# A tile of its own for the last unit's results, and earlier and redistributed moves into `w_in`, in a frequency-domain mixer on eight cores

## The edit

The last unit's results go to a new tile `wf_last` (2 KB per partition), so VectorE's copies no longer wait for unit 13's moves. GpSimd issues the moves of units 0 to 13 alone, and unit 13's wait for half of unit 15's products in place of unit 14's landed `move_y`. Unit 14's two moves are issued by SyncE and by ScalarE, one each, ahead of unit 15's, and count on a semaphore of their own that `last_step` waits for. The transfers are the same in number and size.

```diff
--- before.py
+++ after.py
@@ -979,6 +979,7 @@
 
         z_in = [sb(f"z_in{i}", [128, UNIT_TILES, NIMG * CH]) for i in range(2)]
         fwd = [sb(f"fwd{i}", [128, UNIT_TILES, 128]) for i in range(2)]
+        wf_last = sb("wf_last", [128, UNIT_TILES, NIMG * CH])
 
         inv = sb("inv", [128, 2, 64])
         turn = sb("turn", [NROW, 2, NA])
@@ -1016,6 +1017,7 @@
         out_pairs = d["out"].rearrange("(q i) c h w -> q (i c) (h w)", i=2)
         y_tail = [sem(f"y_tail{q}") for q in range(NPAIR)]
         tail_moved = [sem(f"tail_moved{q}") for q in range(NPAIR)]
+        last_but_one_moved = sem("last_but_one_moved")
         block = own.enter_context(nc.Block())
 
         def wait_saved(eng, *chunk):
@@ -1055,7 +1057,7 @@
 
             pair = slice(2 * CH * q, 2 * CH * q + 2 * CH)
             wait_saved(eng, "inv", NUNIT - 1, q)
-            eng.dma_start(w_in[tile_rows(NUNIT - 1, t), :, pair], wf[(NUNIT - 1) % 2][:, t, pair]
+            eng.dma_start(w_in[tile_rows(NUNIT - 1, t), :, pair], wf_last[:, t, pair]
                           ).then_inc(tail_moved[q], 16)
 
         @block.sync
@@ -1083,6 +1085,8 @@
                 if u >= 1:
                     move_y(sp, u - 1, range(NIMG))
             move_y(sp, NUNIT - 1, (0, 2))
+            wait_saved(sp, "inv", NUNIT - 2, 0)
+            move_w(sp, NUNIT - 2, 0, last_but_one_moved)
             for q in range(NPAIR):
                 move_last_w(sp, q, 0)
             for q in range(NPAIR):
@@ -1114,11 +1118,11 @@
 
             pool.wait_ge(keep["first_stored"], 16 * NTOK)
             pool.wait_ge(rest_stored, 16 * (NTOK - SPLIT_FROM))
-            for u in range(NUNIT - 1):
+            for u in range(NUNIT - 2):
                 wait_saved(pool, "inv", u, 0)
                 if u == NUNIT - 3:
 
-                    pool.wait_ge(y_moved[(u + 1) % 2], 16 * NIMG * ((u + 1) // 2 + 1))
+                    wait_mixed(pool, NUNIT - 1, 0)
                 for t in range(UNIT_TILES):
                     move_w(pool, u, t, w_moved[u % 2])
 
@@ -1199,8 +1203,9 @@
             def last_step(q, c, bank):
                 if (q, c) == (0, 0):
                     pe.wait_ge(last_built, 3 * NMASK)
-                    pe.wait_ge(w_moved[0], 16 * UNIT_TILES * (NUNIT // 2))
-                    pe.wait_ge(w_moved[1], 16 * UNIT_TILES * (NUNIT // 2 - 1))
+                    for moved in w_moved:
+                        pe.wait_ge(moved, 16 * UNIT_TILES * (NUNIT // 2 - 1))
+                    pe.wait_ge(last_but_one_moved, 16 * UNIT_TILES)
                 if c == 0:
                     pe.wait_ge(tail_moved[q], 16 * UNIT_TILES)
                 for j in range(ACH):
@@ -1288,9 +1293,7 @@
                     y = bank[:, 0:ACH * NB].rearrange("p (a b) -> p b a", a=ACH)
                     nc.vector.tensor_tensor(v, y, v, ALU.add).then_inc(saved[name], 1)
                 elif u == NUNIT - 1:
-                    if k == 0:
-                        eng.wait_ge(w_moved[u % 2], 16 * UNIT_TILES * (u // 2))
-                    copy(wf[u % 2][:, :, 2 * CH * k:2 * CH * k + 2 * CH],
+                    copy(wf_last[:, :, 2 * CH * k:2 * CH * k + 2 * CH],
                          bank[:, 0:256].rearrange("p (t n) -> p t n", t=UNIT_TILES)).then_inc(saved[name], 1)
                 else:
                     if u >= 2:
@@ -1301,6 +1304,8 @@
         def _(act):
             saver(act, "act", lambda dst, src: nc.scalar.activation(dst, src, ACT.Copy))
             move_y(act, NUNIT - 1, (1, 3))
+            wait_saved(act, "inv", NUNIT - 2, 0)
+            move_w(act, NUNIT - 2, 1, last_but_one_moved)
             for q in range(NPAIR):
                 move_last_w(act, q, 1)
```

## What the kernel has to compute

```python
x = x + _L0_conv_ref(_ln_c(x), ...)       # layer norm over channels, binary 3x3 convolution, batch norm, residual
t = _to_tokens(x)                         # [32, 3136 tokens, 64 channels]
t = t + _L0_ffn_ref(_ln_t(t), ...)
x = _from_tokens(t, x)

def _stu_conv(phi, u, n):                 # n = 4096
    Vf = jnp.fft.rfft(phi, n=n, axis=0)
    Uf_p = jnp.fft.rfft(u, n=n, axis=1)
    U_plus = jnp.fft.irfft(Vf[None, :, :, None] * Uf_p[:, :, None, :], n=n, axis=1)[:, :sl]
    ...                                   # U_minus the same, with alternating signs

def _compute_spectral(u, sigma, phi, Mpp, Mpm):
    U_plus, U_minus = _stu_conv(phi, u, PADDED_SL)
    s = sigma ** SIGMA_POW
    out = jnp.einsum('btkd,k,kde->bte', U_plus, s, Mpp)
    out = out + jnp.einsum('btkd,k,kde->bte', U_minus, s, Mpm)
    return out

def _stu(u, sigma, phi, Mu, Mpp, Mpm):
    return _compute_spectral(u, sigma, phi, Mpp, Mpm) + _compute_ar_u(Mu, u)
```

## Baseline

| | before |
|---|---|
| time, median of 3 runs | 318.84 us (318.32 to 320.89) |
| profiled execution: its own time / span of the slowest core | 321.03 us / 319.2 us |
| spans of the eight cores | 313.2 to 319.2 us |
| mean granted clock of the eight cores | 0.962 to 0.974 |
| PE busy / VectorE / ScalarE / GpSimd, of the span | 278.9 (87%) / 212.6 (67%) / 179.8 (56%) / 94.4 us (30%) |
| chain that ended last: PE `last_step` (L1208) / DMA `w_in<-wf` | 5% / 3% |

### Profiler output for the unedited kernel

The page is one execution under the profiler, slowest core; times in us unless marked ns, Lnnn a source line. Parts: engine busy times, 40 slices in busy tenths (PEclk is TensorE's granted clock), DMA queues, the critical chain, the costliest instruction groups (busy, mean ns, idle before and its releaser), DMA issues.

```text
span 319.2 us, 9579 instructions; the slowest of 8 cores (313.2 to 319.2 us)
## 1 busy us (share of the span) xinstructions
PE 278.9 (87%) x4069; PEld 217.4 (68%) x4069; DVE 212.6 (67%) x340; ACT 179.8 (56%) x291; POOL 94.4 (30%) x83
## 2 busy tenths in 40 slices
PE   0869895995989889799999999999999999993891
PEld 0436464972487449688887887888888888861891
DVE  1793799688767948666776677676776767731361
ACT  0689987354715547776685667766676666800000
POOL 3600092097572514699011110111101110111000
PEclk9999997899699999999999999999999999999699
DMA  7998450004000096522454344543455343343044
GB/s 150 279 330 319 125 147 2 0 5 110 5 2 0 40 378 181 142 88 84 112 137 130 87 123 121 147 119 92 113 134 146 86 104 88 87 134 81 21 201 201
DMA packets 29596, 38.71 MB, mean 121 GB/s; under 512 B 6800, under 2 KB 25842, under 8 KB 29170
## 3 DMA queue, kind: packets, MB, share of 16 engines
q1 hardware_dynamic: 24682, 33.74, 35.1%
q0 software_dynamic: 4320, 3.98, 5.9%
q10 hardware_dynamic: 552, 0.39, 0.4%
HBM read 16.08 MB, written 8.45 MB: 77 GB/s over the span
## 4 chain that ended last, share of the span: by engine, by line
PE 54%; DMA 4%; issue 1%; ACT 1%; DVE 1%; SPq 1%; POOL 0%; DVEq 0%; POOLq 0%
PE ring L1140 19%; PE mixed L1160 19%; PE x_bank L1134 5%; PE ring L1208 5%; PE ring L1177 4%; DMA w_in<-wf 3%; DMA xn<-xn 1%; PE ring L1195 1%; SPq L1046 1%; ACT hf L1302 0%; ACT packed L1302 0%; DVE xn L1276 0%; POOL w_in L1051 0%; DVE xs L1248 0%; ACT xs L1302 0%
## 5 line engine op out<-in xcount | busy, mean ns | idle before, releaser
L1284 DVE COPY hf<-ring 128x512 f32<-128x512 f32 x125 | 80.5, 684 | 34.3 <-PE ring L1140 34.2
L1302 ACT ACTIVATE hf<-ring 128x512 f32<-128x512 f32 x131 | 71.3, 595 | 50.0 <-PE ring L1140 49.8
L1140 PE MATMUL ring<-v_mov,m_sta 128*128 128x128 f16 x1024 | 69.0, 219 | 1.4 <-PEq L256 1.4
L1160 PE MATMUL mixed<-hf,xs 128*32 128x128 f32 x2046 | 68.7, 276 | 0.0
L1140 PEld LDWEIGHTS ring<-v_mov,m_sta 128*128 128x128 f16 x1024 | 59.1, 98 | 11.4 <-DVE hf L1284 5.8
L1160 PEld LDWEIGHTS mixed<-hf,xs 128*32 128x32 f32 x2046 | 52.1, 109 | 6.7 <-issue 0.6
L1051 POOL DMA_DIRECT2D w_in<-wf x30 | 20.9, 700 | 118.2 <-DVE wf L1298 104.4
L1302 ACT ACTIVATE xs<-x_bank 64x256 f32<-64x256 f32 x62 | 37.7, 608 | 1.8 <-PE x_bank L1134 0.7
L465 PE MATMUL ring_b<-signs_padded,conv_w 128*128 128x448 bf16 x126 | 27.6, 381 | 5.4 <-DVE x L846 5.4
L1276 DVE COPY xn<-mixed 128x512 f32<-128x512 f32 x32 | 22.1, 692 | 8.4 <-PE mixed L1160 8.4
L475 PE MATMUL ring_b<-ident_center,x 128*98 128x128 f32 x128 | 23.3, 350 | 4.7 <-DVE x L846 4.7
(11 more groups left out here) (126 smaller groups left out, 310.4 us busy)
## 6 DMA issues: line engine op xcount, KB each, us to landing
xn<-xn SPq DMA_DIRECT2D x62, 128.0 KB, 2.9
z_in<-signals_scratch SPq DMA_DIRECT2D x32, 128.0 KB, 4.3
w_in<-wf POOLq DMA_DIRECT2D x30, 128.0 KB, 5.0
out_dram<-x SPq DMA_DIRECT2D x2, 1568.0 KB, 5.3
signals_scratch<-w_in SPq DMA_DIRECT2D x6, 512.0 KB, 3.0
w_in<-in_c_fwd SPq DMA_DIRECT2D x4, 512.0 KB, 14.8
fwd<-in_c_both SPq DMA_DIRECT2D x16, 128.0 KB, 4.3
x<-in_x SPq DMA_DIRECT2D x2, 896.0 KB, 9.4
```

The lines of the kernel that those rows point to most:

```text
L1140: mm = nc.tensor.matmul(bank[:, 128 * i:128 * i + 128], m_sta[:, 4 * k + i, :], v_mov[:, 2 * UF * u:2 * UF * u + 2 * UF], start=True, stop ...
L1160: mm = nc.tensor.matmul(out[32 * j:32 * j + 32, s], sta, hf[u % 2][:, f], start=(h == 0), stop=(h == HALVES - 1), tile_position=(0, 32 * j))
L1284: copy(hf[u % 2][:, :, :, 4 * k:4 * k + 4], bank.rearrange("p (e r f) -> p f r e", r=2, f=UF)).then_inc(saved[name], 1)
L1302: saver(act, "act", lambda dst, src: nc.scalar.activation(dst, src, ACT.Copy))
```

## Forecast, written ahead of the run

A chain of transfers ahead of `last_step` was taken to set the end. An earlier start, 3.2 us, plus the clock, 2.2 us, made 5.4; less 0.6 left 4.8 us, hence 314.0 us, range 311.5 to 316.8.

## On the chip

Run time went down by 0.58%.

| | before | after |
|---|---|---|
| time, median of 20 runs each | 319.54 us | 317.76 us |
| ratio after / before, 95% interval | | 0.9942 (0.9918 to 0.9965) |
| profiled execution: its own time / span of the slowest core | 321.03 / 319.2 us | 317.15 / 315.3 us |

The kernel became faster by 0.6%, about 1.8 us; 4.8 us were forecast, and the time lies outside the range.

What follows compares the result with a forecast made beforehand.

Steps and rivals of the forecast that it cites:

- 0.8 had been charged: Before `last_step`: delay allowed for unit 13's and unit 14's moves together, 0.8 us, within a start 3.2 us earlier.
- The chain before: Ahead of `last_step`: unit 13's moves, VectorE's copies, unit 15's moves set its start; removing the first gains 3.2 us.
- 0.5 us for unit 13's moves beside `move_y`: Before `last_step`: 0.5 us added to its start because unit 13's moves now run beside `move_y` of units 14 and 15.
- 0.3 us for unit 14's moves: Before `last_step`: 0.3 us added to its start because unit 14's moves stand ahead of unit 15's in the same two queues.
- The strongest way to a slower end: Before `last_step`: unit 13's moves delay `move_y` of units 14 and 15, unit 14's hold up unit 15's; about 321 us; slower 0.04.
- 2.2 us from the clock: In `last_step`: 4.4 us at half speed cost 2.2 us, saved if the grant stays at 1.00 over a 3 us gap.
- 0.6 us for a core on which it might fall: In `last_step`: 0.6 us taken off the gain since the clock may still fall on some core and the slowest counts.

## Looking back

### Why the gain was a third of the forecast

**The main cause.** The median fell by 1.8 us where 4.8 were forecast. Taking unit 13's moves off the chain worked, but the same moves, issued earlier, and unit 14's, put ahead of unit 15's, cost 2.8 us where 0.8 had been charged, and the granted clock fell all the same where 2.2 us had been counted for its staying up. Counted on each core from the start of unit 15's products, as all starts below (means of eight cores), `last_step` starts at 16.11 us before and 14.75 after; with both sets of moves left out it starts at 11.96.

**The chain before: right.** The forecast had unit 13's moves, the copies behind them and unit 15's moves as what sets the start of `last_step`. With unit 13's and unit 14's moves left out, 16.11 - 11.96 = 4.15 us were gained at the start. Without its 0.8 us for these moves the forecast has 12.5 us from the start of the products on core 4, so this part was even 0.5 us better than forecast. The new tile by itself does not fetch the gain: with GpSimd issuing all moves as before, it brought the start from 16.11 to 15.91 us, as unit 15's moves then ran beside GpSimd's four. That kernel's time, 319.47 us, ratio to before 0.9948 (0.9904 to 0.9991), cannot be told from that of the whole change, 0.9942 (0.9918 to 0.9965).

**0.5 us for unit 13's moves beside `move_y`: too small.** The back transform of unit 15 was taken to start at 7.1 us as before. It started at 8.78 on the mean, on every core, with TensorE waiting 1.8 us for unit 15's `move_y` on core 4. Without unit 13's moves it started at 7.08 on all eight. Once unit 14's moves are out of the way this delay costs 13.85 - 11.96 = 1.9 us. Two of the eight cores before already showed such a delay, with GpSimd's issue at 4.5 and 4.8 us and a second half of the back transform at 10.2 and 11.3 us; core 4, from which the forecast was made, has none.

**0.3 us for unit 14's moves: too small.** They were treated as a short entry in two queues. In fact all moves into `w_in` by SyncE and ScalarE formed one stream of 81 to 86 GB/s at a DMA share of 0.26 to 0.29, and unit 14's 256 KB are 3.0 us of it. Leaving them out brings 14.75 - 13.85 = 0.9 us while `move_y` is late, and 15.33 - 11.96 = 3.4 us when it is not. Unit 13's delay and unit 14's queue lie over each other, so that leaving out unit 13's moves alone gained nothing (15.33 us).

**The strongest way to a slower end: its mechanism was there, its size was not.** The forecast gave the slower end by two delays, unit 13's moves holding up `move_y` and unit 14's moves holding up unit 15's. Both came, except that unit 14's own `move_y` held nothing up (its back transform started at 5.9 to 6.0 us on every core, as before); they ate two thirds of the 4.15 us and did not turn the gain. The early issue of unit 13's moves, which causes the first, is even needed: with these moves waiting for unit 14's landed `move_y` again and the rest of the change kept, the start came at 16.66 us and the kernel took 320.25 us, ratio to before 1.0026 (0.9998 to 1.0055). Where the moves wait so (24 cores of three kernels: before, the new tile alone, and this one), they delay unit 15's `move_y` or not by when they are issued: GpSimd issued at 5.8 to 6.6 us on 17 cores, where nothing was late, and at 4.3 to 4.8 us on seven, where half or all of the back transform started at 9.5 to 12.7 us, later than in the kernel after.

**2.2 us from the clock: wrong.** The forecast took an idle time of 3 us as short enough for the grant most likely to stay at 1.00, and gave no row for it; it kept back 0.6 us for a core on which it might fall. The idle time was 2.5 us on core 4, and the grant fell to 0.50 as `last_step` began. After idle times of 2.2 to 3.3 us `last_step` took 16.1 to 17.8 us on seven of eight cores, and 14.5 only on the one whose clock had fallen and come back before it. The mean rose from 16.29 to 16.70 us. With 19 warming matmuls in place of 8, which leave no gap there, it was 14.43 to 14.51 us on all eight cores and the kernel took 317.53 us, ratio 0.9893 (0.9850 to 0.9935), against 0.9942 (0.9918 to 0.9965) for the change. The price that the forecast put on the clock, 2.2 us, was right for core 4 before (16.62 us against 14.5 at the full clock); that it would be saved was not. The late `move_y` also opened a second idle stretch, of 1.8 us on core 4, just before. Whether it had a part in the fall is not shown: with both sets of moves left out that stretch was gone, and the clock still fell on three of eight cores.

**The sum.** 1.4 us at the start less 0.4 us for a longer `last_step` is the 0.95 us by which the part from unit 15's products to the end shrank, on the mean of eight cores, in the two profiled executions. The medians of 20 runs differ by 1.8 us. The rest is not settled. Two cores before and one after ran all or nearly all of `last_step` at the full clock, in 14.5 to 14.7 us: there the clock had fallen in the wait for a late back transform and come back during the warming matmuls. Over the other cores (six before, seven after) the part takes 39.46 and 38.05 us on the mean, 1.4 us apart.

### What to carry to other kernels

A transfer taken off the chain still has to run somewhere: before pricing it at nothing, list what is in flight in the stretch it moves to, and take the rate of that kind of transfer from the trace (GB/s and DMA share), not only its time to land. A flat DMA share far under 1 with two queues in use, as the 0.26 to 0.29 here, can mean that both feed the same few DMA engines; here a second issuer added no bandwidth, and what was issued ahead was paid for once nothing else was later (3.4 us for 256 KB). Look at all cores of the trace before: two of eight here had already run unit 13's moves beside unit 15's `move_y`, with the delay. And do not book a gain for a clock that stays up unless some row shows it staying up over such a gap.

### What the runs showed of the hardware that was not expected

- Moves into 4 rows issued by SyncE and ScalarE together carried 81 to 86 GB/s at a DMA share of 0.26 to 0.29, while `move_y` in the same two queues reached 313 GB/s at 0.94 (kernel before, core 4, 285.3 to 286.8 us).
- In the kernel after GpSimd's moves into 4 rows ran as 4096-byte packets of 184 to 850 ns on the mean of each microsecond. SyncE's 1024-byte packets, 48 to 49 ns before in the microsecond that starts at 6 us, took 63 ns beside them.
- Whether SyncE's and ScalarE's `move_y` of unit 15, issued from 4.5 us on, were late went with the time at which GpSimd issued its two moves of unit 13: issued at 5.8 to 6.6 us after the start of unit 15's products they delayed the back transform on none of 17 cores, at 4.3 to 4.8 us they delayed it on all seven, its second half to 10.2 to 12.7 us, and at 2.56 us on all eight, its first half to 8.5 to 9.3 us.
- With both sets of moves left out the granted clock fell after only 1.7 us of idle time on three of eight cores and stayed after 1.5 to 1.7 us on five, with the same instructions in the same order; in the changed kernel, with 2.2 to 3.3 us, it fell on seven cores (on the eighth it had fallen and come back before). So an idle time has no fixed price. The Trainium skill, page "TensorE: Matmul & The Clock Gate", section "What's actually happening", says that the window over which the chip judges TensorE's activity is free-running and does not start with the kernel; the split among eight cores at the same gap agrees with it.
